# A gated cross-attention and mixture-of-experts block: a new plan for the side work of a batch

### What is the reference?

```python
x = x + jnp.tanh(g_xattn[0]) * _L0_xattn_ref(_layernorm(x, axis=-1), ctx_768, w_q, w_k, w_v, w_o, b_o)
x = x + jnp.tanh(g_ffn[0]) * _L0_ffn_ref(_layernorm(x, axis=-1), ...)
# _L0_xattn_ref:
sim = jnp.einsum('bhid,bhjd->bhij', q, k) * SCALE
attn = jax.nn.softmax(sim, axis=-1)
out = jnp.einsum('bhij,bhjd->bhid', attn, v)
```

### Which lines change?

The high context halves are made two batches ahead, in unit 18, and the low ones in unit 19, into the same staging tile; the queries go one to a unit, in units 0 to 3, with the waits for each query's buffer now taken by the maxima that read it; `y1`, `ln`, `xf`, `f0`, `f1` and GpSimd's first norm go one unit sooner; GpSimd's `p_lo` units change; the maxima may lie in units 3 to 21 instead of 4 to 20; and `m` moves from unit 21 to unit 22.

```diff
-    for n, i in enumerate((0, 0, 1, 1)):
+    for n, i in enumerate((0, 1, 2, 3)):
         plan[i].append(("q", n))
-    plan[7].append(("y1", 0))
+    plan[6].append(("y1", 0))
     plan[20].append(("y0", 0))
-    plan[7].append(("ln", 0))
-    plan[7].append(("xf", 0))
-    for n, i in enumerate((9, 10, 11, 12, 13, 14, 13, 14, 15, 16, 15, 16, 17, 18, 19, 20, 23)):
+    plan[6].append(("ln", 0))
+    plan[6].append(("xf", 0))
+    for n, i in enumerate((8, 9, 11, 12, 13, 14, 13, 14, 15, 16, 15, 16, 17, 18, 19, 20, 23)):
         plan[i].append(("f", n))
...
-    CTX_AT, NORM1_AT, ACC0_AT, NORM2_AT = 0, 7, 14, 22
-    LO_POOL = (5, 7, 9, 11, 13, 16, 18, 20, 22)
+    CTX_HI_AT, CTX_LO_AT, NORM1_AT, ACC0_AT, NORM2_AT = 18, 19, 6, 14, 22
+    LO_POOL = (4, 5, 8, 10, 12, 16, 18, 20, 22)
...
-    share = {i: 0 for i in range(4, 21)}
+    share = {i: 0 for i in range(3, 22)}
...
-    plan[21].append(("m", 0))
+    plan[22].append(("m", 0))
...
             def body(b, kind, parity):
-                if kind != "last":
-                    ctx_lo(b + 1, 1 - parity)
                 if kind == "first":
+                    ctx_lo(1, 1)
...
                 for i in range(UNITS):
+                    if i == CTX_LO_AT and b + 2 < B:
+                        ctx_lo(b + 2, parity)
...
                     if n == 0:
-                        pe.wait_ge(aux_free, free)
                         pe.wait_ge(ct_in, (b + 1) * 16)
+                    if part == 0 and rt % 3 == 0 and rt // 3 < 4:
+                        pe.wait_ge(aux_free, out_of(("q", rt // 3)))
...
                 for i in range(UNITS):
-                    if i == CTX_AT and kind != "last":
-                        ctx_hi_parts(b + 1, kind, 1 - parity)
+                    if kind == "first" and i == 0:
+                        ctx_hi_parts(1, kind, 1)
+                    if i == CTX_HI_AT and b + 2 < B:
+                        ctx_hi_parts(b + 2, kind, parity)
```

### What did one profiled run look like?

How to read it: one execution, slowest core, us unless ns; L and a number is a source line. 1 busy time by engine, 2 the same in 40 slices (tenths; PEclk the granted TensorE clock), 3 DMA queues, 4 the chain that set the end, 5 groups by cost and what they waited for, 6 DMA issues and landing times.

```text
span 1398.8 us, 34572 instructions
## 1 busy us (share of the span) xinstructions
PE 1265.0 (90%) x14472; PEld 912.5 (65%) x14472; DVE 1034.4 (74%) x1762; ACT 818.2 (58%) x1476; POOL 661.4 (47%) x555
## 2 busy tenths in 40 slices
PE   6789798989999999999998989899999999889998
PEld 4366576766666666667675767676666666557776
DVE  5797777768686868596868687786868685866776
ACT  1346466665666565666565656656665666555664
POOL 3135355454544554444444545445354454544654
PEclk9799999999999999999999999999999999999999
DMA  6204303030313030302112030303031200010000
GB/s 162 62 2 111 78 13 76 13 75 13 76 12 76 12 76 12 71 11 50 35 32 56 13 76 13 76 13 76 13 76 13 60 13 15 1 26 2 8 8 13
DMA packets 122277, 57.27 MB, mean 41 GB/s; under 512 B 108262, under 2 KB 117706, under 8 KB 122122
## 3 DMA queue, kind: packets, MB, share of 16 engines
q1 hardware_dynamic: 122122, 55.07, 17.5%
HBM read 15.38 MB, written 0.82 MB: 12 GB/s over the span
## 4 chain that ended last, share of the span: by engine, by line
PE 59%; DVE 20%; ACT 11%; DMA 5%; issue 4%; POOL 0%; SPq 0%; ACTq 0%; DVEq 0%; POOLq 0%
PE psum L755 13%; DVE p_lo L430 9%; PE psum L736 7%; PE psum L835 7%; PE psum L737 6%; PE psum L738 6%; DMA cT_both<-c_new 5%; PE psum L771 4%; DVE mx L1281 3%; PE psum L867 3%; ACT p_hi L964 3%; PE psum L783 3%; ACT p_hi L959 2%; ACT p L963 2%; PE psum L889 2%
## 5 line engine op out<-in xcount | busy, mean ns | idle before, releaser
L430 POOL TENSOR_TENSOR p_lo<-p,p_hi 128x768 f16<-128x768 f32 (+1 forms) x144 | 273.7, 1905 | 412.8 <-ACT p_hi L959 261.5
L1281 DVE TENSOR_REDUCE mx<-psum 128x1 f32<-128x512 f32 (+1 forms) x585 | 355.0, 651 | 70.6 <-PE psum L835 66.6
L958 ACT ACTIVATE p<-psum 128x768 f32<-128x768 f32 (+1 forms) x256 | 214.0, 836 | 276.7 <-PE psum L738 276.7
L430 DVE TENSOR_TENSOR p_lo<-p,p_hi 128x768 f16<-128x768 f32 (+1 forms) x240 | 326.3, 1359 | 28.6 <-ACT p_hi L959 25.5
L755 PEld LDWEIGHTS psum<-c_both,p_hi 128*128 128x128 f16 x4992 | 283.1, 99 | 88.9 <-issue 31.6
L755 PE MATMUL psum<-c_both,p_hi 128*128 128x97 f16 (+1 forms) x4992 | 326.1, 207 | 5.5 <-ACT acc_sb L974 5.4
L736 PE MATMUL psum<-qk_hi,cT_both 97*128 97x384 f16 (+1 forms) x768 | 259.7, 338 | 30.1 <-ACT p_hi L959 19.4
L737 PE MATMUL psum<-qk_lo,cT_both 96*128 96x384 f16 (+1 forms) x768 | 258.5, 337 | 0.0
L738 PE MATMUL psum<-qk_hi,cT_both 96*128 96x384 f16 (+1 forms) x768 | 256.3, 334 | 0.0
L835 PE MATMUL psum<-cT_both,qk_hi 96*128 96x512 f16 (+1 forms) x585 | 201.9, 371 | 30.7 <-DVE mx L1281 14.3
L963 ACT ACTIVATE p<-psum 128x384 f32<-128x384 f32 (+1 forms) x256 | 130.0, 508 | 151.0 <-PE psum L738 151.0
(11 more groups left out here) (201 smaller groups left out, 2082.2 us busy)
## 6 DMA issues: line engine op xcount, KB each, us to landing
c_both<-c_new SPq DMA_DIRECT2D x16, 768.0 KB, 4.0
ctx_nat<-in_ctx_dram SPq DMA_DIRECT2D x16, 528.0 KB
aT<-a_new SPq DMA_TRANSPOSE x64, 2.9
wg<-in_L_ffn_e_gate_dram SPq DMA_DIRECT2D x1, 1024.0 KB, 5.5
wu<-in_L_ffn_e_up_dram SPq DMA_DIRECT2D x1, 1024.0 KB, 7.9
wd<-in_L_ffn_e_down_dram SPq DMA_DIRECT2D x8, 128.0 KB, 5.1
out_dram<-x SPq DMA_DIRECT2D x4, 200.0 KB
x<-in_x_dram SPq DMA_DIRECT2D x1, 600.0 KB
```

Source lines behind the costliest of these rows:

```text
L430: engine.tensor_tensor(p_lo[0:m, i % 3, 0:w], p32[0:m, i % 3, 0:w], p_hi[0:m, i % 3, 0:w], ALU.subtract).then_inc(lo_made(b, i)[0], 1)
L958: a(to32, src, ACT.Exp, scale=DH ** -0.5)
L1281: v.tensor_reduce(mx[:, rt, part:part + 1], bank[:, 0:w], AX.X, ALU.max)\
```

### What were the times without the change?

| what | before |
|---|---|
| time, median of 3 runs | 1397.75 us (1396.24 to 1400.17) |
| the profiled execution: its time, and its span | 1400.51 us, 1398.8 us |
| TensorE matmul busy | 1265.0 us (90%) |
| VectorE busy | 1034.4 us (74%) |
| ScalarE busy | 818.2 us (58%) |
| GpSimd busy | 661.4 us (47%) |
| chain that ended last, by engine | PE 59%, DVE 20%, ACT 11%, DMA 5%, issue 4% |
| largest lines of that chain besides matmuls | DVE p_lo L430 9%, DMA cT_both 5%, DVE mx L1281 3% |
| one batch in the middle, start of unit 0 to start of unit 0 | 652.42 to 725.79, 73.4 us |

### Did it help?

The kernel now needs 2.7% less time.

The kernel takes 1360.7 us after the change (median of 4 runs, 1358.96 to 1363.43) against 1398.96 us before: a ratio of 0.973, with a 95% interval of 0.9705 to 0.9755, or 38.3 us less. The profiled execution took 1361.45 us with a span of 1359.7 us.

The account below looks back on a forecast made before the run. The prediction took TensorE as the limit for most of a 73.4 us batch. Its terms, 0.8 + 2.5 - 1.1 - 0.4 = 1.8 us a batch, 25 us over 14 batches, gave 1373 us, range 1345 to 1399 us.

Parts of the forecast that it names:

- the jam: Units 8 to 11: VectorE busy 12.1 of 12.2 us, behind through a 3.90 us low half; TensorE idle 2.2 us.
- two thirds of 2.2 us of idle time, and 1 us of hidden slack, 2.5 us a batch: Units 8 to 11: TensorE idle time regained, plus slack hidden under overlapping matmuls; a gain of 2.5 us a batch.
- the early transposition leaves the chain and wins 0.8 us a batch: Transposed context before the maxima: its DMA starts some 4 us sooner, leaves the chain; gain about 0.8 us a batch.
- the row of maxima a unit later costs 1.1 us a batch: Before unit 0: a 2.5 us delay of the transposed row overdraws 1.4 us of slack; loss about 1.1 us.
- 0.4 us for the projection meeting its operand: Unit 6: the projection just meets its transposed operand; a loss of 0.4 us a batch allowed.

Follow-up runs that it names:

- The places alone: The kernel before with projection, norm, `f0`, `f1` and GpSimd's norm a unit sooner and GpSimd's old list of units: 1351.27 us, ratio 0.9659.
- the places and the list: The kernel before with projection, norm, `f0`, `f1` a unit sooner and GpSimd's new list of units for low halves: 1348.58 us, ratio 0.9644.

### Why was the prediction partly right?

The forecast was 1373 us (1345 to 1399), faster; measured were 1360.7 us. The direction was right, and GpSimd's late low half was rightly seen as one cause of the jam. One step had the wrong sign, three the wrong size, and two effects that mattered were not in the sum. The three made the forecast gain too small, while the wrong sign and one of the two effects made it too large; that the time lies inside the range is in part luck.

**The main cause** is that projection, norm, `f0` and `f1` lie a unit sooner. That alone, put into the kernel before, took 1351.3 us against 1399.7, which is 48 us less and more than the whole change won. It ends two waits of TensorE that came once in each batch: 1.0 us for a low half that GpSimd made late behind its norm, and 1.2 us for the operand `kbd` of the self-attention, which was made in the unit just before the one that reads it. All waits of TensorE's matmuls together fell from 64.4 to 30.1 us between 300 and 1150 us; these two are 26.6 us of it. With the late low half goes VectorE's longest instruction: 3.90 us for work that takes it 0.94 us when GpSimd is still.

**Step: two thirds of 2.2 us of idle time, and 1 us of hidden slack, 2.5 us a batch.** Right in kind, undersized. The places alone gave 48 us, or 3.2 us for each of 15 batches, the new list of GpSimd's units with them 50 us. The prediction laid the whole jam to the low halves and missed that `f1`, which makes `kbd`, no longer lies beside `f2`, which reads it. The new list alone also ends the late low half and makes VectorE's low halves as short as both together (1069 ns on average for the 768-wide ones), but it gave only 21 us, with the `kbd` wait still there at 1.4 us. At 1.2 to 1.4 us a batch that wait can be most of the other 27 us; the distance from `f1` to `f2` was not tried by itself.

**Step: the early transposition leaves the chain and wins 0.8 us a batch.** This step failed. The 0.8 us were read wrongly to begin with. They are the idle time of TensorE from 658.40 to 664.50 us, and its waits there are for ScalarE; the one for the DMA comes after, and is 0.4 us a batch on average (4.8 us from 300 to 1150 us):

```profile
660.27 0.68 PE L755 MATMUL psum<-c_both,p_hi 128*128 128x97 f16 x12 [0.38 <-ACT acc_sb L974]
663.90 0.34 PE L736 MATMUL psum<-qk_hi,cT_both 97*128 97x384 f16 x1 [0.38 <-ACT p_hi L959]
665.04 0.38 PE L835 MATMUL psum<-cT_both,qk_hi 96*128 96x512 f16 x1 [0.48 <-DMA cT_both<-c_new]
```

The DMA did leave the chain, but with the context made two batches ahead and nothing else changed the kernel took 1406.0 us, 7 us more than before (ratio 1.0033 to 1.0064). Maxima that don't wait for the DMA put VectorE's low halves of the next units into GpSimd's division of the sums and its own low half. They took 1.97 and 2.01 us instead of 1.32 and 0.94, and TensorE then waited 0.62 and 1.09 us for the maxima instead of 0.48 us for the DMA. The kernel before shows the same in itself: a batch with the DMA wait took 73.4 us, the next one, without it, 74.5 us, with waits of 0.61 and 1.10 us for the maxima.

**Step: the row of maxima a unit later costs 1.1 us a batch.** The wait came, in front of unit 0, 0.73 us a batch on average (0.58 to 1.24 us in 12 batches). But sending the row a unit sooner, with the maxima in one unit less, won 3.7 us in all, some 0.25 us a batch: the four runs of each kernel don't overlap, though the intervals of their ratios do. The prediction took unit 0 to be free to start otherwise. With the row sooner, TensorE waits for ScalarE's exponentials instead, 0.40 and 0.20 us in each batch, so most of the wait for the row was hidden behind others.

**Step: 0.4 us for the projection meeting its operand.** No wait of that kind stands in the trace after from 300 to 1150 us.

**What the prediction left out** is that the parts interact. Context two ahead, queries one a unit and maxima over units 3 to 21 won 17.5 us on the old places (1381.3 us). That was not in the jam of units 8 to 11, where TensorE was idle 2.6 us a batch then and 2.2 us before; its waits in front of a unit's scores, for ScalarE's `p_hi` or for the row, fell from 16.6 to 8.3 us between 300 and 1150 us, and why is open. On the new places the same parts cost 12 us: with the places and the list but without them the kernel took 1348.6 us. What they cost stands in TensorE's waits for maxima from 300 to 1150 us; in part it is made good by those in front of a unit's scores, for `p_hi` or for the row, which fell from 13.8 to 9.3 us. The waits for maxima with the places and the list alone, and then in the kernel after:

```profile
PE psum L835 <- DVE mx L1281: 6.4, 10, 1.1
```

```profile
PE psum L837 <- DVE mx L1285: 23.1, 23, 1.1
```

They make the 2.0 us hole in units 4 and 5, where these lines stand, VectorE first, then GpSimd:

```profile
653.80 0.94 DVE L430 TENSOR_TENSOR p_lo<-p,p_hi 128x768 f16<-128x768 f32 x1
...
656.37 2.07 DVE L430 TENSOR_TENSOR p_lo<-p,p_hi 128x768 f16<-128x768 f32 x1
658.36 3.47 DVE L1285 TENSOR_REDUCE mx<-psum 128x1 f32<-128x512 f32 x6
```

```profile
653.75 2.27 POOL L602 TENSOR_TENSOR a_new<-acc_sb,a_new 128x672 f16<-128x672 f32 x1
655.99 1.63 POOL L430 TENSOR_TENSOR p_lo<-p,p_hi 128x768 f16<-128x768 f32 x1
```

This is the collision that the early context made by itself. In batch 1 the earlier maxima also stood 9.1 us, not 4.7, behind a transposition that was issued after the loads of the expert weights. How the 12 us divide among context, queries and range was not measured.

### What carries over to other kernels?

When two engines block each other, a wait that disappears moves their work, and what counts is what it then meets; try each part of a new plan alone on the old kernel, as here the best part alone beat the whole. Look whether a producer on a loaded engine lies right beside its reader: here a unit more between them went with the end of a wait of 1.2 us a batch. Price a later transfer against the next wait behind it, not against the start of the unit: only what is longer than the wait already there costs time. And before pricing an idle stretch, look at which wait stands in it.

### What did the runs show of the hardware?

VectorE's low half, an instruction with two inputs in SBUF, does not slow down in proportion beside one of GpSimd's, it stands still, and for two that follow each other as for one. GpSimd's two low halves ran from 679.28 to 682.52 in the kernel before, and VectorE's, begun at 679.43, ended at 683.33: 0.81 us after them, where 0.94 us is its whole time alone. Beside a single low half of GpSimd (656.37 in the kernel after, above) it ended 0.82 us after that one. It goes the other way too: GpSimd's last step of the division took 1.42 us in the kernel before and 2.27 us in the kernel after (653.75, above), when VectorE's low half of 0.94 us began at 653.80. The maxima, which read PSUM only, are not touched: six at 658.36, beside a low half of GpSimd at 659.14, took 3.47 us, 0.58 us each, and four at 713.93 in the kernel before, with GpSimd idle, 2.39 us, 0.60 us each.

The Trainium skill, page "SBUF — State Buffer", section "SBUF: two separate sides", calls the port pair that both share an exclusive lock: the one that starts first holds it for its whole instruction and the other fully blocks, and on VectorE's side two-input instructions from SBUF are among those concerned, against a GpSimd instruction that reads SBUF. On the full block the traces agree: 3.90 us is the wait of 3.09 us and 0.81 us of work, and the maxima are free. Which of the two holds it can't be told from their recorded starts when these lie within 0.2 us: at 653.75 GpSimd's began 0.05 us before VectorE's and was the one that waited, and with only the places, the norm and the list put back VectorE's low half began 0.07 us before GpSimd's two (673.18 and 673.25) and took 4.13 us. And the VectorE instruction begun at 679.43 waited for a second GpSimd instruction that started after it.
